# A decoder kernel's last stage: the second norm's sum moved from GpSimd to TensorE, each norm one step later

### Which function is being tuned?

```python
# inside the third sublayer: h = norm(x + attention), then two of eight experts
moe = jnp.einsum('ebsd,bse->bsd', y, w)          # w: two non-zero weights in each row
f = layernorm(h + moe, g2, b2)                   # first norm, with scale g2 and shift b2
# the layer around it
out = _layernorm(x2 + f)                         # second norm, plain; x2 is the sublayer's input
```

### What does the change do?

GpSimd's addition goes. TensorE makes the sum in one of the four idle banks, with two multiplications by the identity: first x2 (with b2), then t2. The second norm of step s now has its moments taken in step s + 4 (BACK), the norms are applied one step later, the roots stand at the front of ScalarE's step, and on VectorE the reciprocal stands behind the mix and on GpSimd -mean and its product stand behind the next share. `pe_total(q - 3)` is issued behind `pe_combine(q)`. The loop has 22 steps where it had 20.

```diff
--- before.py
+++ after.py
@@ -1251,7 +1251,7 @@
 
         x2b = sb("x2b", [P, NT, P])
         y_t = [sb(f"y_t{p}", [P, MT, 2, P]) for p in range(4)]
-        t3, res, y_wb = ([sb(f"{n}_{p}", [P, MT, P]) for p in range(3)] for n in ("t3", "res", "y_wb"))
+        res, y_wb = ([sb(f"{n}_{p}", [P, MT, P]) for p in range(3)] for n in ("res", "y_wb"))
 
         def by_tile(b):
             return b[:, :].rearrange("p (t d) -> p t d", d=P)
@@ -1473,9 +1473,14 @@
         def acc(s):
             return bank[:, s % 4, :].rearrange("p (t d) -> p t d", d=P)
 
+        def total(s):
+            return bank[:, 4 + s % 4, :].rearrange("p (t d) -> p t d", d=P)
+
+        BACK = 4
+
         def halves(q):
 
-            return (0 if q < NS else MT), (2 * MT if q >= 3 else MT)
+            return (0 if q < NS else MT), (2 * MT if q >= BACK else MT)
 
         def sp_combine_rows(s):
             sp.wait_ge(*g_acc(s - 4))
@@ -1495,6 +1500,13 @@
             pe.wait_ge(*g_wb(s))
             pe.matmul(acc(s), ident[:, :], y_wb[s % 3][:, :, :], start=False, stop=True).then_inc(g_h.of(s), 1)
 
+        def pe_total(s):
+            pe.wait_ge(*g_res(s - 4))
+            pe.wait_ge(*x_b(s))
+            pe.matmul(total(s), ident[:, :], x2b[:, s * MT:(s + 1) * MT, :], start=True, stop=False)
+            pe.wait_ge(*g_t2(s))
+            pe.matmul(total(s), ident[:, :], t2[s % 3][:, :, :], start=False, stop=True).then_inc(g_t3.of(s), 1)
+
         def pool_second_share(s):
             pool.wait_ge(*g_h(s - 3))
             pool.wait_ge(*g_ld(s))
@@ -1513,10 +1525,10 @@
         def dve_moments(q):
             lo, hi = halves(q)
             dve.wait_ge(*g_rs(q - 2))
-            if q >= 3:
-                dve.wait_ge(*g_t3(q - 3))
+            if q >= BACK:
+                dve.wait_ge(*g_t3(q - BACK))
             for u in range(lo, hi):
-                v = acc(q) if u < MT else t3[q % 3]
+                v = acc(q) if u < MT else total(q - BACK)
                 i = dve.bn_stats(mst[q % 2][:, u, :], v[:, u % MT, :])
             i.then_inc(g_st.of(q), 1)
             dve.wait_ge(*g_st(q))
@@ -1534,7 +1546,7 @@
             lo, hi = halves(q)
             p = q % 2
             dve.wait_ge(*g_t1(min(q - 2, NS - 1)))
-            dve.wait_ge(*g_res(q - 5))
+            dve.wait_ge(*g_res(q - 2 - BACK))
             dve.wait_ge(*g_pw(q))
             dve.reciprocal(mrs[p][:, lo:hi], mve[p][:, lo:hi]).then_inc(g_ve.of(q), 1)
 
@@ -1552,11 +1564,8 @@
 
         def pool_affine(s):
             pool.wait_ge(*g_t1(s))
+            pool.wait_ge(*g_t3(s - 3))
             pool.tensor_tensor(t2[s % 3][:, :, :], t1[s % 3][:, :, :], brow("g2"), ALU.mult).then_inc(g_t2.of(s), 1)
-            pool.wait_ge(*x_b(s))
-            pool.wait_ge(*g_res(s - 3))
-            pool.wait_ge(*g_t2(s))
-            pool.tensor_tensor(t3[s % 3][:, :, :], t2[s % 3][:, :, :], x2b[:, s * MT:(s + 1) * MT, :], ALU.add).then_inc(g_t3.of(s), 1)
 
         def act_normed(q, j, o, v):
             for t in range(MT):
@@ -1570,40 +1579,39 @@
             act_normed(q, 0, t1[q % 3], acc(q)).then_inc(g_t1.of(q), 1)
 
         def act_last_norm(q):
-            act.wait_ge(*g_sto(q - 6))
+            act.wait_ge(*g_sto(q - BACK - 3))
             act.wait_ge(*g_rs(q))
-            act_normed(q, 1, res[q % 3], t3[q % 3]).then_inc(g_res.of(q - 3), 1)
+            act_normed(q, 1, res[(q - BACK) % 3], total(q - BACK)).then_inc(g_res.of(q - BACK), 1)
 
         for q in range(3):
             sp_combine_rows(q)
         act.wait_ge(s_set, settings + 1)
-        for q in range(NS + 4):
+        LAST = NS + BACK
+        pool_second_share(0)
+        for q in range(LAST + 2):
             if q + 3 < NS:
                 sp_combine_rows(q + 3)
-            if q == 0:
-                pool_second_share(0)
-            if q >= 1:
-                dve_rescale_last(q - 1)
-            if q >= 1:
-                pool_rescale_last(q - 1)
+            if 1 <= q <= LAST:
+                act_roots(q - 1)
             if q + 1 < NS:
                 pool_second_share(q + 1)
             if q < NS:
                 pe_combine(q)
                 dve_mix(q)
+            if 1 <= q <= LAST:
+                dve_rescale_last(q - 1)
+                pool_negate_means(q - 1)
+                pool_rescale_last(q - 1)
+            if 0 <= q - 3 < NS:
+                pool_affine(q - 3)
+                pe_total(q - 3)
+            if q < LAST:
+                dve_moments(q)
             if 2 <= q < NS + 2:
-                pool_affine(q - 2)
-            if q < NS + 3:
-                pool_negate_means(q)
-            if q < NS + 3:
-                dve_moments(q)
-            if 1 <= q <= NS:
-                act_first_norm(q - 1)
-            if q >= 4:
-                act_last_norm(q - 1)
-                sp_combine_store(q - 4)
-            if q < NS + 3:
-                act_roots(q)
+                act_first_norm(q - 2)
+            if q >= BACK + 2:
+                act_last_norm(q - 2)
+                sp_combine_store(q - BACK - 2)
         for s in range(NS - 3, NS):
             sp.wait_ge(*g_sto(s))
 
```

### What does the profiler show before the change?

How to read it: one execution, slowest core, us unless ns; L and a number is a source line. 1 busy time by engine, 2 the same in 40 slices (tenths; PEclk the granted TensorE clock), 3 DMA queues, 4 the chain that set the end, 5 groups by cost and what they waited for, 6 DMA issues and landing times.

```text
span 1139.1 us, 49485 instructions
## 1 busy us (share of the span) xinstructions
PE 1009.9 (89%) x19469; PEld 778.1 (68%) x19469; DVE 842.0 (74%) x2358; ACT 683.9 (60%) x1613; POOL 857.2 (75%) x830
## 2 busy tenths in 40 slices
PE   5999999989999999889899999878999999998652
PEld 2666666656666666666666666668998889998431
DVE  8577777776888888888888888745665677775685
ACT  2345555545666666556565556447676667776476
POOL 2577777866777766989889889867777777776696
PEclk8899999989999999999999999759999999999785
DMA  4556432323333333434343333222322355541562
GB/s 135 151 170 180 131 98 76 97 63 84 98 109 106 107 107 111 122 107 115 99 113 106 99 103 102 73 65 77 88 76 79 104 146 152 150 118 50 167 188 87
DMA packets 153186, 125.49 MB, mean 110 GB/s; under 512 B 22123, under 2 KB 141420, under 8 KB 152924
## 3 DMA queue, kind: packets, MB, share of 16 engines
q1 hardware_dynamic: 131996, 92.36, 29.3%
q0 software_dynamic: 8416, 17.38, 4.7%
q10 hardware_dynamic: 12544, 12.59, 3.7%
HBM read 45.64 MB, written 30.95 MB: 67 GB/s over the span
## 4 chain that ended last, share of the span: by engine, by line
PE 42%; POOL 23%; issue 14%; ACT 9%; DVE 9%; DMA 2%; ACTq 1%; POOLq 0%; DVEq 0%; SPq 0%
PE bank L1329 10%; PE bank L1338 9%; POOL Plo L875 8%; POOL block_rows L892 4%; POOL rstd L884 3%; DVE st L980 2%; PE bank L702 2%; ACT O L835 2%; PE bank L513 2%; PE bank L632 2%; PE bank L563 2%; PE bank L586 2%; PE bank L614 2%; ACT O L971 1%; POOL t L1559 1%
## 5 line engine op out<-in xcount | busy, mean ns | idle before, releaser
L875 POOL TENSOR_TENSOR Plo<-P 128x1024 f16<-128x1024 f32 x192 | 363.5, 1896 | 114.5 <-ACT P L829 63.0
L1382 POOL DMA_INDIRECT expert_rows<-yo,ix x135 | 167.8, 1243 | 56.0 <-issue 34.6
L1353 ACT ACTIVATE G<-bank,we 128x128 f32<-128x128 f32 x540 | 154.1, 368 | 67.5 <-PE bank L1329 67.4
L925 DVE TENSOR_REDUCE mx<-bank 128x16 f16<-128x1024 f32 x128 | 156.7, 1224 | 26.4 <-PE bank L539 25.7
L892 POOL DMA_INDIRECT block_rows<-xs,slots x128 | 132.4, 1034 | 40.0 <-issue 30.8
L1329 PE MATMUL bank<-hTb,we 128*128 128x128 f32 x1080 | 148.0, 281 | 8.0 <-ACT hTb L1345 6.6
L1364 DVE COPY we<-wx 128x1156 f32 x135 | 107.1, 794 | 55.8 <-issue 45.7
L586 PEld LDWEIGHTS bank<-Vh,P 64*128 64x128 bf16 x3072 | 121.1, 93 | 39.1 <-issue 22.6
L1338 PE MATMUL bank<-we,G 128*128 128x128 f32 x1080 | 145.8, 279 | 0.4 <-ACT G L1353 0.4
L586 PE MATMUL bank<-Vh,P 64*128 64x17 f16 (+1 forms) x3072 | 139.6, 169 | 4.8 <-POOL Plo L875 3.0
L1329 PEld LDWEIGHTS bank<-hTb,we 128*128 128x128 f32 x1080 | 135.2, 197 | 11.3 <-ACT hTb L1345 8.2
(11 more groups left out here) (204 smaller groups left out, 2068.4 us busy)
## 6 DMA issues: line engine op xcount, KB each, us to landing
Kst<-kh SPq DMA_DIRECT2D x192, 64.0 KB
Qz<-qh SPq DMA_DIRECT2D x192, 64.0 KB
xrow<-block_rows SPq DMA_DIRECT2D x135, 65.0 KB
y_t<-expert_rows SPq DMA_DIRECT2D x16, 512.0 KB, 4.2
Kst<-kl SPq DMA_DIRECT2D x96, 64.0 KB
Qz<-ql SPq DMA_DIRECT2D x96, 64.0 KB
xs<-x SPq DMA_DIRECT2D x16, 256.0 KB, 3.4
cT<-ctxt SPq DMA_DIRECT2D x16, 256.0 KB, 3.2
```

The source lines that it names most:

```text
L875: pool.tensor_tensor(Plo[n % 3][:, :], P32[n % 3][:, :], upper(n), ALU.subtract).then_inc(f_Pl.of(n), 1)
L925: dve.tensor_reduce(columns, bank[:, S_BANK:S_BANK + 2, :].rearrange("p r (j i k) -> p r j i k", i=2, k=S), AX_X, ALU.max, negate=True).th ...
L1353: i = act.activation(G[b][:, c, :], bank[:, 2 + p, c * P:(c + 1) * P], ACT.Gelu_apprx_tanh, bias=we[b][:, B1 + c:B1 + c + 1])
L1382: pool.indirect_dma_start(ydst[:, :], bass.IndirectOffsetOnAxis(ix2[s % DEEP][:, :], 0), yo[s % DEEP][:, :], None).then_inc(b_sc.of(s), 16)
```

### How long did it take before?

| | before |
|---|---|
| median time | 1146.8 us |
| profiled execution, its own time | 1140.41 us |
| its span | 1139.1 us |
| combine in it | about 1056 to 1139 us |
| busy in the whole span: PE, DVE, ACT, POOL | 1009.9, 842.0, 683.9, 857.2 us |
| busy from 1085 to 1105 us: PE, DVE, ACT, POOL | 12.71, 16.99, 15.30, 18.70 us |

### What was predicted before the run?

The prediction took a loop over TensorE, VectorE and GpSimd to bound combine at 6.7 us a step. The loop's +31 us and -5 for the first and last steps sum to +26 us, giving 1172 us, range 1155 to 1186.

### What happened to the run time?

Change in run time: +2.7%.

The changed kernel takes 1176.16 us (median, 1163.15 to 1183.26) against 1140.81 us for the kernel before in the same comparison: a ratio of 1.027, 95% interval 1.0222 to 1.0318. It is slower, by 35.4 us between the medians. The ratio compares fast executions alone, without the changed kernel's two slow ones (1182.26 and 1183.26 us): the means of what is left are 1172.97 and 1142.12 us, 30.9 apart.

The account below looks back on a forecast made before the run.

Parts of the forecast that it names:

- a loop of waits over TensorE, VectorE and GpSimd: In combine, between steps 3 and 15: said to bind 12 times, 12 x (6.7 - 4.15) = +31 us.
- The engine load: Combine's steady step, 4.15 us, set by GpSimd: without its 1.27 us pass, VectorE would pace about 3.7 us.
- The loop at full clock: Combine's step: links of 5.96 us plus five handovers of about 0.05 to 0.1, making 6.3 us.
- The clock: Combine's step: one wholly at the lower clock costs some 3 us more; 0.4 taken on the mean, hence 6.7.
- Start and tail: Combine's first steps lose GpSimd's addition, its last run shorter though there are two more: -5 us.
- The rival: Combine's loop overlaps more, so VectorE's 3.7 us paces steps: about 1140 us; chance within 2% 0.40, faster 0.03.

### Why was the prediction right, and where its sizes were off?

It said slower, 1172 us with a range of 1155 to 1186, by a loop of waits over TensorE, VectorE and GpSimd that binds in 12 steps; measured were 1176.16 us, 35.4 above the kernel before where 26 were forecast. The loop is there, link for link. That the time came so close is in part luck: the forecast was added to 1146.8 us, the kernel before's median of three executions, and its median of ten is 1140.81; and inside the sum one term was too long and another too short.

**The main cause.** The new order of the instructions closes a loop once a step. TensorE finishes the step's sum; VectorE mixes (adds its share to the sum) and then takes the reciprocal of the step before; GpSimd's small product with it is issued ahead of the product with g2; TensorE's new matmul waits for that product; and TensorE's next sum stands behind the new matmul in its queue. Nothing in the arithmetic asks for this loop: the g2 product's input is ready earlier. ScalarE had written it by 1083.33 us in one step of the trace, and the product started at 1085.58, right behind the small product that waited for the reciprocal. With GpSimd's g2 product issued ahead of the small product, and nothing else moved, the kernel took 1134.38 us, 0.9898 of the kernel before instead of 1.027, and the step 3.60 us instead of 6.82. With the reciprocal put back ahead of the mix, and nothing else moved, it took 1151.31 us and the step 4.52. Two cuts on two engines open the same loop, though the second leaves a longer one, 8.73 us for two steps. With the sum given back to GpSimd in the new order the kernel took 1146.12 us, so the later norms alone are not the cost. The amount of TensorE's added work is not the cost either: all of it is still there in the kernel of 1134.38 us, and with only its product for x2 left out the changed kernel took 1188.34 us, not less. Of the 31.1 us by which twelve steps grew, 20.3 are the loop at full clock and 10.8 the lower clock of TensorE's links in it, as told under the clock.

The Trainium skill, "PSUM — Partial Sum Buffer", section "Engine vs sequencer instructions", says that the queues of ScalarE, VectorE and GpSimd are strictly first in, first out, and that matmuls start and complete in program order. The trace agrees for GpSimd and TensorE. GpSimd's product with g2 stood behind the small product until 1085.58 us, as just told. Where TensorE's pair for t2 waited until 1080.99 us, its eight matmuls for the next step's h started at 1081.95, though none of their operands comes out of that pair.

**The engine load.** That GpSimd set the step before, and that its addition was worth removing, was right: it was busy 47.70 of 50.77 us, and with the sum on TensorE and the g2 product issued first the step was 0.6 us shorter than before. The bound which then holds was named wrongly. The prediction had VectorE pace an open loop at 3.7 us and did not count TensorE's load at all; it is TensorE, four products of 0.86 to 0.89 us at full clock, busy 41.72 of 43.22 us, with VectorE close behind at 40.38.

**The loop at full clock.** Forecast were 6.3 us once around the loop, measured 5.91. The terms of VectorE and GpSimd were right (mix and reciprocal to the end of the g2 product, 3.0 us with the handovers, by the changed kernel's timeline from the mix at 1077.99 to TensorE's start at 1080.99). TensorE's three links were read from instructions whose durations overlap (1.0, 1.05 and 1.13, together 3.18); following one another they cost 1.12, 0.89 and 0.88 in the chain, 2.89.

**The clock.** For steps in which TensorE runs at the lower clock the prediction added 0.4 us a step; measured were 6.82 - 5.92 = 0.90. This term of the step was less than half of what it should be, and it was mostly hidden because the full-clock term erred by 0.4 us the other way; the sum, 6.7, lies near 6.82. The price of a wholly slow step was about right: forecast some 3 us, and in the longest step TensorE's three links took 2.08, 1.71 and 1.72 us, 2.6 more than at full clock. What was too low was how often it happens: six of the twelve steps took 7.50 to 8.46 us. With TensorE's gap filled by one repeated pair of matmuls the twelve steps took 71.05 us at a granted clock of 1.00, against 81.84 at 0.85. So of the 31.1 us by which the twelve steps grew, 20.3 are the loop (71.05 - 50.77) and 10.8 the clock. The Trainium skill, "TensorE: Matmul & The Clock Gate", section "What's actually happening", says that the low clock is the default and activity releases it. That agrees with the traces, as the kernels ran at 0.70, 0.85 and 1.00 when TensorE had two matmul instructions less, as many, and two more a step. Before the change the clock was lower still (0.80) and cost these steps nothing: from 1068 to 1121 us the chain that ended last is GpSimd's, without one instruction of TensorE.

**Start and tail.** For the first steps and the last ones, in which the loop does not bind, the forecast was -5 us, measured -2.2 + 1.5 = -0.7. The start did lose GpSimd's addition; the tail, with two steps more, did not run shorter.

**What is left.** In the profiled executions combine took 30.3 us more. The medians lie 35.4 us apart, the means of ten executions of each kernel 32.8, and without the changed kernel's two longest (1182.26 and 1183.26 us) 30.9, so combine explains nearly all of what the shorter ones show. Two profiled executions can't settle the last microseconds: the work ahead of combine, which the change doesn't touch, ended 4.1 us earlier in the changed kernel's than in the one of before (first mix at 1055.44 and 1059.57). Among the changed kernel's executions the longer ones have a lower mean granted clock (1163.15 us at 0.954, 1180.38 us at 0.942), but where in them the clock was low no trace shows.

**The rival.** The way to a kernel that isn't slower was that the loop would overlap away, so that VectorE paced the steps, with 1140 us. It did not in the change as made; the kernel with the g2 product issued first, which opens the loop, took 1134.38 us, below the estimate, and TensorE paced it.

### What carries over to other kernels?

When work moves to another engine, don't compare only the engines' loads: write down each engine's order for one step, add the waits between engines, and follow every path that comes back to its start one or more steps later; its length, divided by the steps it spans, is a lower bound of the step, whatever the loads are. Where such a loop exists, look for a link that is only issue order and issue the instruction whose inputs are oldest first, which here turned a loss of 2.7% into a gain of 1.0%. And when TensorE enters the limiting chain, price its links at both clocks: in these runs filling the gap that the loop left it brought the granted clock from 0.85 to 1.00 and took 10.8 us off twelve steps.

### What did the runs show of the hardware that was not expected?

Less TensorE work made these steps slower and more made them faster. With TensorE's pair of matmul instructions for x2 left out twelve steps took 95.96 us (TensorE busy 58.33, clock 0.70); with it 81.84 (clock 0.85); with it done twice 71.05 (54.16, clock 1.00) and three times 71.07 (64.46, clock 1.00). The steps' idle gap ahead of the pair for t2 was 3.12 us without the x2 pair, 2.17 with it once and 1.31 with it twice, in the steps looked at. TensorE's busy time was even longer without the pair than with it doubled, as a remaining product took up to 1.8 times as long (1.92 us against 1.05 for eight matmul instructions).
